# Router norms of the second routed stage: roots by Newton steps on the vector engine

## What was changed

Four square roots on the scalar engine, those of the router groups of this stage, are left out. In their place the vector engine computes `1/sqrt(v + eps)` itself: a first guess from the bits of the float, then three Newton steps. Groups 0 and 1 are done in one call on 128 x 8 values, groups 2 and 3 in a call each on 128 x 4 values. The other stages keep their square roots.

```diff
@@ quad_attention, scalar
                 if late:
-                    if t == 2:
-                        route.deviation(act, 0)
-                        route.deviation(act, 1)
                     for key in extras(t, 1):
                         extra(key)
                 if now:
                     exponentials(t, 4)
-                if late and t == 4:
-                    route.deviation(act, 2)
@@ quad_attention, vector: residual of the first tile
-                    route.apply(0, m.X)
-                    route.apply(1, m.X)
+                    route.roots(0, 2)
+                    route.apply_rooted(0, m.X)
+                    route.apply_rooted(1, m.X)
                     dve.wait_ge(y_done, written[("y2", t)] + 1)
                     route.moments(2, m.X)
@@ quad_attention, vector: last rounds
                     if t == 5:
-                        route.apply(2, m.X)
+                        route.roots(2, 3)
+                        route.apply_rooted(2, m.X)
@@ new function
+def newton_root(nc, own, var, y, tmp):
+    ve, half, t = tmp
+    dve = nc.vector
+    def step(ins):
+        own.done(ins)
+        own.wait()
+    own.done(dve.tensor_scalar(half, var, -0.5, -0.5 * EPS, ALU.mult, ALU.add))
+    step(dve.tensor_scalar(ve, var, 1.0, EPS, ALU.mult, ALU.add))
+    step(dve.tensor_scalar(y.bitcast(I32), ve.bitcast(I32), -0.5, ROOT, ALU.mult, ALU.add))
+    for _ in range(3):
+        step(dve.tensor_tensor(t, y, y, ALU.mult))
+        step(dve.tensor_tensor(t, t, half, ALU.mult))
+        step(dve.scalar_tensor_tensor(y, t, 1.5, y, ALU.add, ALU.mult))
@@ Route
+    def roots(self, lo, hi):
+        by = lambda a: a.rearrange("p (b i) -> p b i", i=TB)[:, :, lo:hi]
+        self.dve.wait_ge(self.var_ready, hi)
+        newton_root(self.nc, self.line, by(self.mv[:, :, 1]), by(self.rs[:]), [by(self.newton[:, n]) for n in range(3)])
+
+    def apply_rooted(self, k, src):
+        for t in self.each(k):
+            last = self.nc.vector.tensor_scalar(self.pay[:, 0, t, 0:D], src[:, t], self.mv[:, t, 0:1], self.rs[:, t:t + 1],
+                                                ALU.subtract, ALU.mult)
+        last.then_inc(self.x_ready, 1)
@@ Lead2.scalar
         route.turned_rows(act, 2)
-        route.deviation(act, 3)
         route.turned_copies(act, 2)
@@ Lead2.vector
         route.choose(2)
-        route.apply(3, x)
+        route.roots(3, 4)
+        route.apply_rooted(3, x)
         route.place(2)
```

More of the change, by code:

```diff
@@ L36 @@
 CAP3 = 256
+ROOT = float(0x5f3759df)
 NFULL = NT
@@ L1326, in __init__ @@
         self.stats, self.mv = sb("stats", [P, NT, 6]), sb("mv", [P, NT, 2])
-        self.std, self.rs = sb("std", [P, NT]), sb("rs", [P, NT])
+        self.std, self.rs, self.newton = sb("std", [P, NT]), sb("rs", [P, NT]), sb("newton", [P, 3, NT])
         self.L, self.tot = sb("logits", [P, TB, E]), sb("tot", [P, E])
```

## The program it belongs to

```python
def _layernorm(x, axis=-1, eps=1e-05):
    m = jnp.mean(x, axis=axis, keepdims=True)
    v = jnp.var(x, axis=axis, keepdims=True)
    return (x - m) / jnp.sqrt(v + eps)

def _L2_ffn_ref(hidden_states, Wr, W1, W2):
    x = hidden_states.reshape(-1, D)
    router_logits = x @ Wr.T
    routing_weights = jax.nn.softmax(router_logits, axis=-1)
    top_w, top_idx = jax.lax.top_k(routing_weights, 2)
    top_w = top_w / jnp.sum(top_w, axis=-1, keepdims=True)
    comb = jnp.zeros((T, E)).at[jnp.arange(T)[:, None], top_idx].add(top_w)
    h = jax.nn.silu(jnp.einsum('td,edf->tef', x, W1))
    y = jnp.einsum('tef,efd->ted', h, W2)
    return jnp.einsum('te,ted->td', comb, y)

x = x + jnp.tanh(g_xattn[2]) * _L2_xattn_ref(_layernorm(x), ctx_1024, ctx_1024, ...)
x = x + jnp.tanh(g_ffn[2]) * _L2_ffn_ref(_layernorm(x), L2_ffn_Wr, L2_ffn_W1, L2_ffn_W2)
```

## Where the time went without the edit

| | before |
|---|---|
| median of 3 runs | 1389.69 us |
| profiled execution, its own time | 1398.8 us |
| span of the profiled execution | 1396.8 us |
| TensorE (PE) busy | 1114.7 us, 80% |
| VectorE (DVE) busy | 702.7 us, 50% |
| ScalarE (ACT) busy | 616.6 us, 44% |
| GpSimd (POOL) busy | 454.4 us, 33% |
| granted TensorE clock, mean | 0.878 of full speed |

### Profiler output for the unedited kernel

One profiled execution on the slowest core, in us unless ns is written; L12 is line 12 of the kernel. 1 busy time (PEld: TensorE's weight loads), 2 busy tenths in 40 slices (PEclk: granted clock), 3 DMA queues, 4 the chain that ended last, 5 costly groups with the idle time before them and its releaser, 6 DMA issues. The chain is left out here.

```text
span 1396.8 us, 26596 instructions
## 1 busy us (share of the span) xinstructions
PE 1114.7 (80%) x8678; PEld 764.2 (55%) x8678; DVE 702.7 (50%) x3353; ACT 616.6 (44%) x1537; POOL 454.4 (33%) x645
## 2 busy tenths in 40 slices
PE   5997965399989999979998766997577999951793
PEld 3675844287854666664344654787453444441573
DVE  4563657133367777644453454111767888664002
ACT  3443543133358766624212331333473666620453
POOL 1673634433314545510001545344010000016343
PEclk8998988599999999999997885799695999975797
DMA  7499230222029990001740003464231222050443
GB/s 207 126 282 225 60 106 31 69 78 86 17 80 124 123 172 2 1 28 33 151 86 16 3 17 104 135 174 127 60 113 61 59 71 57 19 148 23 111 114 95
DMA packets 148022, 125.39 MB, mean 90 GB/s; under 512 B 14025, under 2 KB 124505, under 8 KB 147896
## 3 DMA queue, kind: packets, MB, share of 16 engines
q1 hardware_dynamic: 133016, 104.53, 32.2%
q0 software_dynamic: 7824, 15.47, 4.2%
q10 hardware_dynamic: 7056, 3.81, 1.0%
HBM read 88.91 MB, written 37.70 MB: 91 GB/s over the span
## 5 line engine op out<-in xcount | busy, mean ns | idle before, releaser
L938 ACT ACTIVATE L_Z<-L_Z,L_nmx 128x154 f32<-128x154 f32 x256 | 105.1, 414 | 42.3 <-DVE L_nmx L988 42.2
L3158 DVE CUSTOM_DVE_ANT_0 L3s_masked<-L3s_psS,L3s_trilw 128x512 f32<-128x512 f32 (+3 forms) x256 | 109.1, 487 | 28.6 <-PE L3s_psS L3057 28.1
L324 POOL TENSOR_TENSOR L_Z<-L_Z,L_mx 128x512 f32<-128x512 f32 x84 | 88.5, 1054 | 103.3 <-DVE L_mx L674 103.3
L3129 ACT ACTIVATE L3s_E<-L3s_psT 128x512 f32<-128x512 f32 (+1 forms) x192 | 87.7, 531 | 48.5 <-PE L3s_psT L3070 48.3
L807 POOL TENSOR_TENSOR L_Z<-L_Z,L_rin 128x488 f32<-128x488 f32 x64 | 64.0, 1000 | 110.8 <-DVE L_rin L996 110.8
L674 DVE CUSTOM_DVE_ANT_0 L_Z<-L_psS,L_Z 128x154 f32<-128x154 f32 x256 | 63.4, 313 | 59.6 <-PE L_psS L379 49.8
L849 PE MATMUL L_psS<-L1k_G,L_xnT 128*128 128x462 f32 x192 | 82.4, 525 | 3.0 <-DVE L_nmx L988 1.6
L988 DVE CUSTOM_DVE_ANT_0 L_Z<-L_psS,L_mask 128x154 f32<-128x154 f32 x256 | 67.7, 312 | 11.5 <-PE L_psS L849 10.3
L555 ACT ACTIVATE L_E<-L_psT 128x512 f32<-128x512 f32 x84 | 46.5, 596 | 61.1 <-PE L_psT L392 58.9
L1006 DVE COPY L_PT<-L_psT 122x512 f32<-122x512 f32 x64 | 43.6, 681 | 40.1 <-PE L_psT L859 39.3
L2291 DVE TENSOR_TENSOR L0f_h<-L0f_h,L0f_psB 128x384 f32<-128x384 f32 (+1 forms) x64 | 31.2, 488 | 64.2 <-PE L0f_psB L2253 51.8
(11 more groups left out here) (555 smaller groups left out, 2848.4 us busy)
## 6 DMA issues: line engine op xcount, KB each, us to landing
L_Z<-in_fside_Bx16xSxS SPq DMA_DIRECT2D x16, 1232.0 KB, 9.6
L2f_w<-in_L_ffn_W SPq DMA_DIRECT2D x39, 256.0 KB
slotsL<-empty SPq DMA_DIRECT2D x1, 8320.5 KB, 75.7
L1m_cb<-comb_rows SPq DMA_DIRECT2D x8, 1024.0 KB
L3f_w<-in_L_ffn_fc_w SPq DMA_DIRECT2D x32, 256.0 KB
L0f_w<-in_L_ffn_W SPq DMA_DIRECT2D x24, 256.0 KB
L3s_QS<-q_parts SPq DMA_DIRECT2D x144, 32.0 KB
L3s_KS<-k_parts SPq DMA_DIRECT2D x48, 96.0 KB
```

Source lines behind the costliest of these rows:

```text
L324: nc.gpsimd.tensor_tensor(Z[:, t % NZ, h, 0:KM_], Z[:, t % NZ, h, 0:KM_], top.broadcast_to([P, HG, KM_]), ALU.subtract).then_inc(z_ready, 1)
L938: last = nc.scalar.activation(Z[:, t % 2, h], Z[:, t % 2, h], ACT.Exp, scale=-1.0, bias=nmx[:, t % 2, h:h + 1], accum_out=sums[:, t % 2, h ...
L3129: nc.scalar.activation(E[:, g.par, h, EO[group[0]]:EO[group[0]] + wd], psT[:, k, 0:wd], ACT.Exp).then_inc(t_free, 1)
L3158: last = nc.vector.tensor_tensor_reduce(masked[:, k, at:at + wd], psS[:, k, at:at + wd], trilw[:, S - wd:S], 1.0, LOW, ALU.add, ALU.max, m ...
```

## Measured

Slower: a run takes 0.51% more time than it did.

The change made the kernel slower: ratio 1.0051, with a 95% interval of 1.0031 to 1.0070. The medians of five runs each are 1397.38 us after and 1389.08 us before; their quotient alone would be 1.0060. A second timing of the same kernel, taken with the experiments, gave 1.0040 (1.0019 to 1.0061). The time lies just above the range that was given, up to 1395.8 us; "slower by over 0.3%", which came about, had been given a chance of 0.28.

What follows compares the result with a forecast made beforehand. The prediction saw no engine full and a chain through the vector engine setting the order of the work. It summed 2.0 + 2.2 - 1.3 = +2.9 us to 1392.6 us, range 1389.5 to 1395.8 us.

Steps and rivals of the forecast that it cites:

- the vector engine's chain: End of the third cross attention and head of the second routed stage: no engine full, this chain orders the work.
- middle call: Second place, roots of tile 2: adds 2.4 us on the vector engine between longer waits for TensorE, counted as zero.
- The length of the chain, 2.4 us: Newton routine: twelve small operations, eleven in dependent steps of about 0.22 us, so about 2.4 us.
- 2.0 and 2.2 us net: Last attention tile 2.0 us later, two reciprocals saved; norm of the head's last router tile 2.2 us later, one saved.
- the first delay: First place, score maxima of the last attention tile, for which GpSimd waits: the tile starts 2.0 us later.
- Minus 1.3 us: Exponential's 1.28 us table load goes, said to stand right ahead of the copy the first expert's product waits for.
- a way to the other side: Stalls between last attention tiles and in the head may end by DMA, swallowing both additions: 1388.4 us.

## Looking back

### Why the prediction was right and wrong

The main cause of the measured slowdown (ratio 1.0051, in a second timing 1.0040) is the Newton routine on the vector engine. It is a serial chain of 2.3 us, and two of its three calls stand on the path to the next stage's experts. With the routine alone left out and everything else as after the change, the kernel took 0.9990 of the time before, 0.5 to 0.6% less than with it.

**That the vector engine's chain bounds this part: right.** The forecast put the roots on the path in the attention's last rounds and in the head, and not in the call between them. With the roots of router groups 0 and 1 back on the scalar engine the last attention tile was back at its old time (0.00 us), and the ratio was 1.0017. With the root of group 3 back instead, the head added no delay of its own, and the ratio was 1.0031. The two together, 0.0048, are what the change as a whole costs (0.0040 and 0.0051). The middle call stayed free: with the first call undone the next stage began only 0.37 us late. GpSimd's run of ten scatters sets the beginning of that stage; the last residual, which the middle call delays, ends at 837.14 us after the change, 1.7 us before the vector engine begins that stage (838.87). The vector engine did wait for the root of this middle place before the change, 0.81 and 0.56 us in the two traces, but not for the two others.

**The length of the chain, 2.4 us, and 2.0 and 2.2 us net: right.** It was 2.29 us: twelve small operations of 0.17 us, the first two 0.07 us apart, the others 0.20 us. The net delays were 1.86 us at the last attention tile and 2.08 to 2.20 us in the head, in four traces.

**That the first delay is carried on unchanged: right in the mean; a single trace is off by up to 1 us.** In four traces with the first call in it the delay was 1.86 to 1.88 us at the last attention tile and 2.56, 3.01, 1.50 and 1.39 us at the first scatter, 2.1 us in the mean. The spread goes with TensorE's clock. These are the rows of busy time of the 24 us that begin 6 us behind the vector engine's first residual with router rows in it, where the marks start too (stretch, its length, busy us of TensorE, its weight loads, vector engine, scalar engine, GpSimd; then the granted clock, DMA share and GB/s). First the kernel before in its second trace, and after the change with groups 0 and 1 back on the scalar engine, both without the first call:

```profile
804.61:828.61 24.00, 19.57 (x287) 17.32 (x288) 15.10 (x102) 11.76 (x23) 11.23 (x14) 0.86 0.06 17
803.11:827.11 24.00, 20.69 (x284) 18.35 (x284) 14.54 (x102) 9.75 (x20) 10.71 (x14) 0.79 0.05 16
```

Then the kernel after in its two traces, with group 3 back, and with the load back, all with the first call:

```profile
805.22:829.22 24.00, 18.61 (x233) 16.48 (x235) 14.60 (x101) 9.32 (x18) 9.27 (x12) 0.79 0.04 10
805.24:829.24 24.00, 20.05 (x213) 17.55 (x212) 14.05 (x98) 8.97 (x18) 8.87 (x12) 0.64 0.03 10
803.15:827.15 24.00, 18.49 (x282) 15.84 (x280) 16.37 (x112) 9.56 (x19) 10.08 (x13) 0.86 0.05 14
806.77:830.77 24.00, 18.38 (x282) 15.99 (x280) 16.51 (x112) 9.77 (x20) 10.19 (x13) 0.86 0.05 14
```

TensorE works in part of this stretch at its lower level, 1.2 GHz, and in the rest at 2.4 GHz. From the mean clock the time at the lower level is 7 us for 0.86, 10 us for 0.79 and 17 us for 0.64. The lower the clock, the later the first scatter. But the clock isn't the change's: without the first call it was 0.86 and 0.79, with it 0.86 (twice), 0.79 and 0.64. At equal clock the first call cost 1.4 to 1.5 us (0.86) and 2.0 us (0.79, 2.56 against 0.55). Why it comes out low for so long in one execution and not in another, the runs don't show.

**"Minus 1.3 us" for the table load that goes: wrong, and this is the step that failed.** The forecast read that the load "stands right ahead of the copy that the first expert's product waits for". It did, in the trace it was read from. That trace held gaps of 6.2, 8.9 and 3.0 us that no engine of this core ends, in the attention's last tiles and in the head. In it TensorE came to the expert rows 2.1 us later behind the last run of scatters than in the second trace, found them there, and then waited 1.73 us for the copy. In a second trace of the same kernel the gaps are absent; TensorE waits 1.91 us for the second tile's rows, and the copy behind the table load is done 0.05 us before that wait ends. After the change the routing exponential did come 1.4 us earlier against the scatters: it was 3.07 us later than in that second trace, the last run of scatters 4.51 us. But the second expert tile was 4.58 us later, as the scatters were. In seven traces that tile is turned 26.3 to 26.5 us after the start of the last run of scatters, in three with the load and in four without it. The load's removal gave nothing that shows beside that spread of 0.3 us. Its 1.3 us fell into the wait for the rows, and those follow the last scatters, which the Newton steps had delayed.

The Trainium skill, page "ScalarE: Activation LUTs", section "What ACT_TABLE_LOAD costs", gives about 1283 ns for such a load and 1380 ns of drain on top. The first number is in every row here (1.28 us). Of the second nothing shows: in the second trace of before the load begins 0.02 us after the copy before it ends, and the exponential 0.02 us after the load. For this case the measured 1.3 us hold.

**The sum.** Forecast: 2.0 + 2.2 - 1.3 = 2.9 us. Shown: 2.1 from the first call in the mean of four traces, 2.2 from the third, 0 from the load, 4.3 us. At the second expert tile the three traces with all calls have 4.58, 5.50 and 3.47 us, 4.5 in the mean. One product later they have 5.26, 5.51 and 3.52 us; what is added there differs from trace to trace, as does the wait for the third tile's rows (0.77 us, none and 0.15 us).

Without the term of -1.3 us the forecast would have been 4.2 us and 1393.9 us, inside its range; the measured 1397.38 us lies outside it all the same. By the ratios the change costs 7.1 us in the first timing (interval 4.3 to 9.7) and 5.6 us in the second (2.6 to 8.5). The second would give 1395.2 us, inside the range. So the failed term explains 1.3 us of the miss. The remaining 1 to 3 us the runs don't settle: 4.2 us lies inside the second interval and 0.1 us below the first.

The forecast had named a way to the other side, gaps that end by the transfers and swallow the additions. It didn't come about: the gaps belonged to a single execution of eight.

### What to carry to other kernels

A root that another engine has ready before it is wanted costs the chain only its reciprocal, here 0.2 us. Moved onto the engine that carries the chain, it costs every dependent step, here 12 operations and 2.3 us for eight numbers a row. Ask first whether the engine that is relieved was ever waited for. And when a term rests on which of two waits ends last, look whether the trace holds gaps ahead of it that nothing explains, and whether the profiled execution is slower than all timed ones: a stall upstream can hide the wait that ends last otherwise. One trace as the reference also hides how far two traces of one kernel lie apart.

### What was not expected of the hardware

Small dependent operations of the vector engine had a fixed price here: 0.17 us each and 0.20 us from start to start, with 4 columns as with 8. The operation on integers took 0.40 us in place of 0.17 once (row at 830.05 us of the trace after), in 13 calls of five traces.

TensorE's clock differs between executions of one kernel at the same place in the program. In the stretch from 6 to 30 us behind the first router residual the kernel after was granted 0.79 in one trace and 0.64 in another, and its first scatter came 0.45 us apart. The kernel without any root was granted 0.93, and its gain of 0.43 us had grown to 1.94 us there. A single pair of traces would have put such differences down to the change.

Executions of one kernel spread more than the effects looked for: 29 runs of the kernel before lay between 1380.68 and 1397.41 us, and its first profiled execution was 12 us longer than the second (spans of 1396.8 and 1384.6 us).
